# A graph network's attention loop: a second of five products with the edge counts on GpSimd, and the clamp of the other three in VectorE's product

## The chip, the core and the metric

The kernel runs on one core of one Trainium2 chip. The metric is device time in microseconds of one execution, the median of several. The core has TensorE (PE, matrix products), VectorE (DVE), ScalarE (ACT), GpSimd (POOL) and SyncE (SP, which issues DMAs). Each takes its own instructions in order and is held by semaphores.

## The reference

Four layers of a graph network over 3125 nodes of 128 features and 53125 directed edges (both directions and self loops), each behind a layer norm and a relu and added to its input. The change lies in the third, two graph attentions (GAT), the first with two heads, the second with one:

```python
def gat_conv(x, W, att_src, att_dst, bias, src, dst, heads, out_ch, n):
    xw = (x @ W).reshape(n, heads, out_ch)
    a_src = jnp.einsum('nhc,hc->nh', xw, att_src)
    a_dst = jnp.einsum('nhc,hc->nh', xw, att_dst)
    alpha = jax.nn.leaky_relu(a_src[src] + a_dst[dst], NEG_SLOPE)
    amax = jax.ops.segment_max(alpha, dst, num_segments=n)
    ex = jnp.exp(alpha - amax[dst])
    denom = jax.ops.segment_sum(ex, dst, num_segments=n)
    coef = ex / (denom[dst] + EPS)
    msg = coef[:, :, None] * xw[src]
    out = jax.ops.segment_sum(msg, dst, num_segments=n)
    return out.reshape(n, heads * out_ch) + bias
```

## The kernel before

The 3125 nodes are 25 windows (`W`) of 125 (`P`). An early stage counts, for each pair of nodes, the edges between them into `K` (125 x 25 x 3125 values of float16, source nodes in partitions). So an attention is dense: for every source window b and every group g of five destination windows (`GROUP` 5, `GC` 625 columns) the kernel makes a 125x625 block of exp(alpha - max), multiplies it by the counts in `K`, and adds it up over b by matmuls with the block as the stationary side and the projected features as the moving one. A column of ones beside the features gives the denominator. The maximum for each destination is found before that, in a pass over `K` on VectorE (line 1021).

There are three such loops (u = 0, 1, 2: two heads and the second attention). Each has five groups g, each group five rounds q, each round five slots i of a buffer `zs`, so a loop has 125 blocks. A block passes through:

1. line 1043, VectorE, "the minimum": the slot becomes min(AB0 + c(9), AB1), where AB are two rows by destination, spread over the partitions by a DMA, and c(9) is a column of the table `cols`, a scalar for each source. It waits until TensorE has used the block five before it (`z_used`). This is the negated exponent, up to a term by source.
2. line 672, ScalarE, "the clamp": relu(slot + c(10)), with c(10) = -0.2 times the source's score. For pairs joined by an edge it is not negative anyway, up to rounding; for the others it keeps the exponential at 1 or below, so that the product with a count of zero is zero.
3. line 675, ScalarE: exp(-slot), behind a wait for the clamp.
4. the product with the counts: for slot 0 (`POOL_SLOTS`) on GpSimd, line 528; for slots 1 to 4 on VectorE, line 1050.
5. line 1371, TensorE: five float32 matmuls of 125x125 by 125x129 (ten records), in the order of the slots, waiting for `pool_z_ready` at slot 0 and for `z_ready` at the others.

On VectorE the order is written out: the minimum of slot i + 2, then the product of slot i (or nothing, where GpSimd has it). Behind the first round of the next group stands "the division" of the group before (lines 1060 to 1063): it waits for the last matmuls of the group and reads their sums in PSUM, and TensorE waits for it before it writes the next group's. The order there is: minimum of slot 2, division, minimum of slot 3. SyncE's queue carries the rows of `AB` for the group after the next and the outputs.

Of the kernel before, what the change touches and what calls it, by code (L numbers as in the profile page):

```python
# [24 lines left out]
P = 125  # L25
W = N // P
# [12 lines left out]
MSG_ROUNDS, MSG_SLOTS, HALF = 55, 8, 4  # L39
SUM_BANKS = (1, 2, 3, 6)  # L40
MAX_PARTS = ((0, 1600), (1600, N))
POOL_SLOTS = (0,)
GROUP = 5
GROUPS = W // GROUP
GC = GROUP * P
KEEP = 12
BIG = 3.0e38
SLOPE = 0.2
# [7 lines left out]
ALU = mybir.AluOpType  # L56
ACT = mybir.ActivationFunctionType
# [16 lines left out]
def before(stage):  # L74

    n = 0
    for name, rounds in STAGES:
        if name == stage:
            return n
        n += rounds  # L80
    raise KeyError(stage)
# [6 lines left out]
def gnn(nc, a, out):  # L88
    ctx = ExitStack()
    with ctx:  # L90
        def sb(name, shape, dt=f32):
            return ctx.enter_context(nc.sbuf_tensor(name, shape, dt))
# [3 lines left out]
        def sig(name):  # L96

            if name not in sems:
                sems[name] = ctx.enter_context(nc.semaphore(name))
            return sems[name]  # L100
# [20 lines left out]
        K = sb("K", [128, W, NP], f16)  # L121
# [6 lines left out]
        bias = sb("bias", [128, 9, D])  # L128
# [83 lines left out]
        cols = take(14, W)  # L212
        AB = [take(2, GC) for _ in range(2)]
        zs = take(GROUP, GC)
# [247 lines left out]
        def _(pool):  # L462
# [56 lines left out]
            for u in range(3):  # L519
# [4 lines left out]
                for g in range(GROUPS):  # L524
                    with pool.Fori(0, GROUPS) as q:
                        for i in POOL_SLOTS:
                            pool.wait_ge(sig("exp_ready"), q * GROUP + (u * W * GROUPS + g * W + i + 1))
# [6 lines left out]
        def _(act):  # L534
            def copy_round(n, pairs, func=ACT.Copy, **kw):

                act.wait_ge(sig("dense_ready"), n + 1)
                for dst, src in pairs:
                    ins = nc.scalar.activation(dst, src(mm_of(n)), func, **kw)  # L539
                ins.then_inc(sig("dense_copied"), 1)  # L540

            def turned(stage, dst):

                for g in range(GROUPS):
                    copy_round(before(stage) + g,
                               [(dst[:, g * GC:(g + 1) * GC].rearrange("p (w n) -> p w n", w=GROUP), lambda mm: mm[:, 0:GROUP, 0:P])])

            def straight(stage, dst):
                for g in range(GROUPS):
                    copy_round(before(stage) + g, [(dst[0:P, g * GROUP:(g + 1) * GROUP, 0:D], lambda mm: mm[0:P, 0:GROUP, :])])  # L550
# [111 lines left out]
            for u in range(3):  # L662
                if u:

                    act.wait_ge(sig("o_out"), 16 * u * GROUPS)
                copy_round(before(f"rows{u}"), [(yg[0:2 * W].rearrange("p a b -> p (a b)")[:, 0:P],
                                                 lambda mm: mm[0:2 * W, 0, 0:P])])
                def exponential(g, q, c):
                    b = q * GROUP + c

                    act.wait_ge(sig("min_ready"), q * GROUP + (u * W * GROUPS + g * W + c + 1))
                    nc.scalar.activation(zs[0:P, c, :], zs[0:P, c, :], ACT.Relu, bias=cols[0:P, 10, bass.ds(b, 1)])\  # L672
                        .then_inc(sig("held"), 1)
                    act.wait_ge(sig("held"), q * GROUP + (u * W * GROUPS + g * W + c + 1))
                    nc.scalar.activation(zs[0:P, c, :], zs[0:P, c, :], ACT.Exp, scale=-1.0).then_inc(sig("exp_ready"), 1)  # L675

                for g in range(GROUPS):
                    with act.Fori(0, GROUPS) as q:
                        for c in range(GROUP):
                            exponential(g, q, c)  # L680
                if u == 1:
                    for n, (_, other) in enumerate(elus):
                        act.wait_ge(sig("elu_in"), n + 1)
                        nc.scalar.activation(other[0:P], other[0:P], ACT.Exp).then_inc(sig("elu_out"), 1)
                        turned(f"gat_o{n}T", other)
                    straight("gat_x2", xw)
            roots(5)
            for v in range(2):
                with act.Fori(0, GROUPS) as g:
                    for w in range(GROUP):  # L690
                        i = g * GROUP + (v * W + w)
# [9 lines left out]
        def _(dve):  # L701
            v_ = nc.vector
# [3 lines left out]
            def link(ins):  # L706

                done[0] += 1
                ins.then_inc(step, 1)
                dve.wait_ge(step, done[0])  # L710
# [94 lines left out]
            with dve.Fori(0, GCN_ROUNDS) as r:  # L805
# [49 lines left out]
                for j in range(CNT_PER_ROUND):  # L855
                    count_hots(j)
                    half, i = divmod(j, TABLES)
# [113 lines left out]
            c = lambda n: cols[0:P, n, :]  # L971
# [13 lines left out]
            for u in range(3):  # L985
# [47 lines left out]

                v_.tensor_tensor(c(7), c(6), c(1), ALU.subtract)
                v_.tensor_scalar_mul(c(9), c(0), SLOPE - 1.0)
                link(v_.tensor_scalar_mul(c(10), c(0), -SLOPE))
                v_.scalar_tensor_tensor(c(8), c(1), -SLOPE, c(6), ALU.mult, ALU.add).then_inc(sig("ab_made"), 1)

# [7 lines left out]
                def counted(g, q, i):  # L1046

                    if i not in POOL_SLOTS:
                        dve.wait_ge(sig("exp_ready"), q * GROUP + (u * W * GROUPS + g * W + i + 1))
                        v_.tensor_tensor(zs[0:P, i, :], zs[0:P, i, :],  # L1050
                                         K[0:P, bass.ds(q * GROUP + i, 1), g * GC:(g + 1) * GC].rearrange("p a d -> p (a d)"),
                                         ALU.mult).then_inc(sig("z_ready"), 1)

                def divide(g):

# [11 lines left out]
                def minimum_and_counted(g, q, i):  # L1067

                    minimum(g, *((q, i + 2) if i < GROUP - 2 else (q + 1, i + 2 - GROUP)))
                    counted(g, q, i)  # L1070
# [4 lines left out]
                for g in range(GROUPS):  # L1075
                    if g:

                        for i in range(GROUP):
                            minimum_and_counted(g, 0, i)
                            if i == 0:  # L1080
                                divide(g - 1)
                    with dve.Fori(1 if g else 0, GROUPS - 1) as q:
                        for i in range(GROUP):
                            minimum_and_counted(g, q, i)
                    for i in range(GROUP):
                        if i < GROUP - 2:
                            minimum(g, GROUPS - 1, i + 2)
                        elif g < GROUPS - 1:
                            if i == GROUP - 2:
                                dve.wait_ge(*scores_in(u, g + 1))  # L1090
                            minimum(g + 1, 0, i + 2 - GROUP)
                        counted(g, GROUPS - 1, i)
# [48 lines left out]
            for v in range(2):  # L1141
                with dve.Fori(0, GROUPS) as g:
                    n = 0
                    base = done[0]
                    for w in range(GROUP):
                        i = g * GROUP + (v * W + w)
# [36 lines left out]
        def _(pe):  # L1183
# [47 lines left out]
            with pe.Fori(0, GCN_ROUNDS) as r:  # L1231
# [20 lines left out]
                for j in range(CNT_PER_ROUND):  # L1252
                    m = r * CNT_PER_ROUND + j
                    pe.wait_ge(sig("chot_ready"), m + 1)
                    pe.wait_ge(sig("cnt_copied"), m + (1 if j else 2))
                    mmul(PS[0:P, 4 + j % 2, 0:W * Q], slohot[:, j % 2, 0:P], khot[:, j % 2, :], start=True, stop=True)\  # L1256
                        .then_inc(sig("csum_ready"), 1)
                    if j == 0:

                        _, window = nc.values_load_multi_w_load_instructions(  # L1260
                            IK[0:1, bass.ds(r * GCN_STEPS, GCN_STEPS)], engines=[mybir.EngineType.PE], min_val=0, max_val=W - 1,
                            skip_runtime_bounds_check_because="steps' windows lie in this range by their construction")
                    if 2 <= j < 2 + GCN_STEPS:
                        pick(j - 2)
                    if 3 <= j < 3 + GCN_STEPS:
                        add_up(j - 3)
# [81 lines left out]
            for u in range(3):  # L1348
# [12 lines left out]
                def chunk(g, b, i, first, b_round=0):  # L1361


                    by_pool = i in POOL_SLOTS
                    slots = [x for x in range(GROUP) if (x in POOL_SLOTS) == by_pool]
                    q = 0 if isinstance(b, int) else b_round
# [91 lines left out]
```

## Time and profile before

| | us |
|---|---|
| median of three runs | 3701.95 |
| lowest and highest run | 3699.08, 3702.09 |
| span of the profiled execution | 3692.8 |
| PE busy | 1969.2 |
| DVE busy | 2430.3 |
| ACT busy | 1428.9 |
| POOL busy | 1297.0 |

The span is from the first to the last instruction of one profiled execution. The loops of the change run from about 2376 to 2588, 2711 to 2919 and 3122 to 3338 us. Busy time is the sum of instructions' durations, and an instruction that stands still inside the engine counts as busy. Consecutive VectorE instructions overlap by some 0.08 us in the records, so the interval between starts is what they cost in a row. The names in the rows are those of the program's buffers: `U` holds `zs`, `AB` and `cols`, `K` the counts, `PS` is PSUM.

### The profile page before, as it was taken

The page shows a single profiled execution, that of the slowest core. Times are in us where ns is not written, and L with a number is a line of the kernel's source. Part 1 is how long each engine was busy: PE and PEld are TensorE (multiplying, and loading weights), DVE is VectorE, ACT ScalarE, POOL GpSimd, SP SyncE. Part 2 cuts the span into 40 slices and gives each one's busy share as a digit, 9 for nine tenths or more (in the row PEclk, how much of TensorE's full clock was granted, in tenths as well). Part 3 has the DMA queues.
Part 4 walks back from the last instruction along what each step waited for, and adds up shares of the span by engine and source line. Part 5 has one row for each costly group of instructions (what it writes and reads, how often), then busy time and mean ns, then how long its engine had stood idle before and what let it go on. Part 6 is the DMA issues. An engine that isn't in the chain of part 4 may idle for free.

```text
span 3692.8 us, 57694 instructions
## 1 busy us (share of the span) xinstructions
PE 1969.2 (53%) x11848; PEld 1605.7 (43%) x11849; DVE 2430.3 (66%) x5674; ACT 1428.9 (39%) x3083; POOL 1297.0 (35%) x1102
## 2 busy tenths in 40 slices
PE   0355555555555012877778740288058521881977
PEld 0233344333334012666666540177047521771966
DVE  5766676776666014666666665699979767995332
ACT  0254555555555001333333320198058610881101
POOL 2366666666666001767767500011002100110000
PEclk9976776777676556999999975599579865995989
DMA  4355555555554331545555421000000100002001
GB/s 126 73 82 84 84 80 79 81 80 83 84 84 75 113 109 40 139 133 137 136 135 133 105 95 53 14 21 14 21 24 21 30 13 14 21 14 56 0 1 35
DMA packets 229909, 251.37 MB, mean 68 GB/s; under 512 B 20811, under 2 KB 166359, under 8 KB 228361
## 3 DMA queue, kind: packets, MB, share of 16 engines
q1 hardware_dynamic: 151173, 190.99, 16.4%
q0 software_dynamic: 78688, 59.77, 14.4%
q8 instruction: 27, 0.44, 0.1%
q14 instruction: 21, 0.17, 0.0%
HBM read 187.93 MB, written 62.75 MB: 68 GB/s over the span
## 4 chain that ended last, share of the span: by engine, by line
issue 17%; DVE 13%; PE 12%; DMA 9%; POOL 6%; ACT 2%; DVEq 1%; POOLq 0%; ACTq 0%; SPq 0%; PEldq 0%
POOL U L477 5%; DMA U<-p_d,index 5%; PE PS L1400 5%; DVE U L1043 4%; DVE U L1050 4%; PE PS L1371 4%; DMA xw_d<-K 1%; PE PS L1286 1%; DVE U L1021 1%; DMA U<-o_d 1%; ACT U L672 1%; PE PS L1214 1%; DMA U<-rows_d 1%; PE PS L1355 1%; DMA K<-x_d 1%
## 5 line engine op out<-in xcount | busy, mean ns | idle before, releaser
L502 POOL DMA_INDIRECT sum_d<-U,index x440 | 693.0, 1575 | 376.5 <-ACT U L579 287.3
L1371 PE MATMUL PS<-U 125*125 (+1 forms) x3750 | 515.0, 291 | 156.3 <-POOL U L528 84.3
L1371 PEld LDWEIGHTS PS<-U 125*125 125x125 f32 x3750 | 462.6, 198 | 209.0 <-issue 179.9
L1256 PE MATMUL PS<-wts,U 128*125 128x500 f16 x572 | 310.6, 543 | 342.5 <-DVE U L844 336.0
L477 POOL DMA_INDIRECT U<-p_d,index x440 | 425.1, 966 | 192.1 <-issue 100.9
L587 ACT ACTIVATE U<-PS 125x500 f16<-125x500 f32 x572 | 337.2, 589 | 384.0 <-PE PS L1256 362.3
L528 POOL TENSOR_TENSOR U<-U,K 125x625 f32<-125x625 f32 x75 | 116.3, 1551 | 895.3 <-ACT U L675 476.7
L1043 DVE SCALAR_TENSOR_TENSOR U<-U 125x625 f32<-125x625 f32 x375 | 387.6, 1048 | 53.3 <-DMA U<-rows_d 29.2
L852 DVE TENSOR_TENSOR K<-K,U 125x500 f16 x572 | 235.8, 412 | 175.3 <-ACT U L587 171.2
L672 ACT ACTIVATE U<-U 125x625 f32<-125x625 f32 x375 | 302.2, 806 | 82.3 <-DVE U L1043 81.9
L843 DVE TENSOR_SCALAR wts<-keys,U 128x500 f16<-128x500 f16 x572 | 234.6, 410 | 115.3 <-issue 114.8
L1249 PE MATMUL PS<-wts,U 128*128 128x128 f32 x880 | 221.9, 342 | 149.0 <-ACT wts L570 148.9
L1256 PEld LDWEIGHTS PS<-wts,U 128*125 128x125 f16 x572 | 94.3, 165 | 454.5 <-DVE U L844 354.5
L675 ACT ACTIVATE U<-U 125x625 f32<-125x625 f32 x375 | 272.0, 725 | 11.9
L1021 DVE SCALAR_TENSOR_TENSOR U<-K,U 125x1600 f32<-125x1600 f32 (+1 forms) x150 | 263.5, 1841 | 0.0
L539 ACT ACTIVATE U<-PS 128x625 f32<-128x625 f32 (+5 forms) x91 | 44.6, 578 | 533.0 <-PE PS L1357 404.7
L1050 DVE TENSOR_TENSOR U<-U,K 125x625 f32<-125x625 f32 x300 | 239.7, 800 | 9.7 <-ACT U L675 9.7
L1249 PEld LDWEIGHTS PS<-wts,U 128*128 128x128 f32 x880 | 172.4, 243 | 167.2 <-ACT wts L570 163.5
L1400 PE MATMUL PS<-U,K 125*125 125x257 f16 (+1 forms) x1250 | 188.5, 312 | 101.6 <-DVE U L1125 77.3
L1286 PE MATMUL PS<-ident,U 128*128 128x128 f32 x880 | 187.1, 294 | 97.8 <-DMA U<-p_d,index 91.7
L1238 PE MATMUL PS<-U 125*128 x880 | 229.7, 352 | 0.0
L625 ACT ACTIVATE K<-PS,bcol 128x512 f32<-128x512 f32 x110 | 75.6, 687 | 392.7 <-PE PS L1287 392.7
(190 smaller groups left out, 3566.8 us busy)
## 6 DMA issues: line engine op xcount, KB each, us to landing
U<-src_d SPq DMA_DIRECT2D x88, 320.0 KB
K<-pen_d SPq DMA_DIRECT2D x110, 256.0 KB
U<-dl_d SPq DMA_DIRECT2D x88, 312.5 KB
K<-dl_d SPq DMA_DIRECT2D x110, 250.0 KB
U<-rows_d SPq DMA_DIRECT2D x15, 610.4 KB
k_d<-K SPq DMA_DIRECT2D x5, 1562.5 KB
K<-sum_d SPq DMA_DIRECT2D x5, 1562.5 KB
K<-k_d SPq DMA_DIRECT2D x5, 1562.5 KB
```

What stands on the lines that cost most here:

```text
L477: pool.indirect_dma_start(dst, None, rows, bass.IndirectOffsetOnAxis(ap=index, axis=0)).then_inc(sem, 16)
L502: pool.indirect_dma_start(sum_d[t], bass.IndirectOffsetOnAxis(ap=index[:, n:n + 1], axis=0), rows[:, t, :], None, compute_op=ALU.add).then ...
L587: nc.scalar.activation(cnt[0:P, j % 3, :], PS[0:P, 4 + j % 2, 0:W * Q], ACT.Copy)\
L672: nc.scalar.activation(zs[0:P, c, :], zs[0:P, c, :], ACT.Relu, bias=cols[0:P, 10, bass.ds(b, 1)])\
L675: nc.scalar.activation(zs[0:P, c, :], zs[0:P, c, :], ACT.Exp, scale=-1.0).then_inc(sig("exp_ready"), 1)
L1021: v_.scalar_tensor_tensor(macc_att[0:P, d0:d1], K[0:P, bass.ds(b, 1), d0:d1].rearrange("p a d -> p (a d)"), cols[0:P, 2, bass.ds(b, 1)], m ...
L1043: v_.scalar_tensor_tensor(zs[0:P, i, :], AB[g % 2][0:P, 0, :], cols[0:P, 9, bass.ds(q * GROUP + i, 1)], AB[g % 2][0:P, 1, :], ALU.add, ALU ...
L1050: v_.tensor_tensor(zs[0:P, i, :], zs[0:P, i, :], K[0:P, bass.ds(q * GROUP + i, 1), g * GC:(g + 1) * GC].rearrange("p a d -> p (a d)"), ALU ...
L1249: mmul(PS[:, 6 + s % 2, 0:D], src_row[half][:, t * EDGES:(t + 1) * EDGES], picked[:, s % 2, :], start=True, stop=True).then_inc(sig("summe ...
L1256: mmul(PS[0:P, 4 + j % 2, 0:W * Q], slohot[:, j % 2, 0:P], khot[:, j % 2, :], start=True, stop=True)\
L1371: last = mmul(PS[0:P, 3 + w, 0:D + 1], zs[0:P, i, w * P:(w + 1) * P], rows, start=first, stop=False, skip_group_check=True)
L1400: last = mmul(PS[0:P, 3 + w, 0:size], K[0:P, b, bass.ds(g * GC + w * P, P)], hs[0:P, b, 0:size], start=b == 0, stop=b == W - 1)
```

## The change

Slot 3's product goes to GpSimd as well, with clamp and exponential as before. For slots 1, 2 and 4 ScalarE's clamp is left out; its term by source becomes the exponential's bias (a new column c(13), of the other sign), and the product's instruction takes a min with 3e38 first, which turns an infinity into a finite number, so that a count of zero still makes it zero. GpSimd's slots are counted on `held` by their own number now.

```diff
-POOL_SLOTS = (0,)
+POOL_SLOTS = (0, 3)
...
                     act.wait_ge(sig("min_ready"), q * GROUP + (u * W * GROUPS + g * W + c + 1))
-                    nc.scalar.activation(zs[0:P, c, :], zs[0:P, c, :], ACT.Relu, bias=cols[0:P, 10, bass.ds(b, 1)])\
-                        .then_inc(sig("held"), 1)
-                    act.wait_ge(sig("held"), q * GROUP + (u * W * GROUPS + g * W + c + 1))
-                    nc.scalar.activation(zs[0:P, c, :], zs[0:P, c, :], ACT.Exp, scale=-1.0).then_inc(sig("exp_ready"), 1)
+                    if c in POOL_SLOTS:
+                        nc.scalar.activation(zs[0:P, c, :], zs[0:P, c, :], ACT.Relu, bias=cols[0:P, 10, bass.ds(b, 1)])\
+                            .then_inc(sig("held"), 1)
+                        act.wait_ge(sig("held"), q * len(POOL_SLOTS) + ((u * GROUPS + g) * GROUPS * len(POOL_SLOTS)
+                                                                        + POOL_SLOTS.index(c) + 1))
+                        nc.scalar.activation(zs[0:P, c, :], zs[0:P, c, :], ACT.Exp, scale=-1.0).then_inc(sig("exp_ready"), 1)
+                    else:
+                        nc.scalar.activation(zs[0:P, c, :], zs[0:P, c, :], ACT.Exp, bias=cols[0:P, 13, bass.ds(b, 1)], scale=-1.0)\
+                            .then_inc(sig("exp_ready"), 1)
...
                 v_.tensor_scalar_mul(c(9), c(0), SLOPE - 1.0)
+                v_.tensor_scalar_mul(c(13), c(0), SLOPE)
...
-                        v_.tensor_tensor(zs[0:P, i, :], zs[0:P, i, :],
-                                         K[0:P, bass.ds(q * GROUP + i, 1), g * GC:(g + 1) * GC].rearrange("p a d -> p (a d)"),
-                                         ALU.mult).then_inc(sig("z_ready"), 1)
+                        v_.scalar_tensor_tensor(zs[0:P, i, :], zs[0:P, i, :], BIG,
+                                                K[0:P, bass.ds(q * GROUP + i, 1), g * GC:(g + 1) * GC]
+                                                .rearrange("p a d -> p (a d)"), ALU.min, ALU.mult).then_inc(sig("z_ready"), 1)
```

## Rows read from the trace of the kernel before

**Rows 1.** Engines' busy time by stretch: the three loops, and 35 us of the first.

```profile
core 0: us, PE busy (x) PEld busy (x) DVE busy (x) ACT busy (x) POOL busy (x), PEclk, DMA share, GB/s
2376.40:2588.00 211.60, 167.23 (x1210) 151.24 (x1210) 194.39 (x249) 185.55 (x252) 38.94 (x25) 0.92 0.06 18
...
2711.50:2919.00 207.50, 165.50 (x1208) 148.40 (x1209) 197.90 (x249) 179.01 (x247) 38.68 (x25) 0.93 0.06 18
...
3122.00:3338.00 216.00, 171.75 (x1250) 153.55 (x1250) 203.35 (x258) 183.18 (x251) 38.71 (x25) 0.93 0.06 18
...
2394.00:2429.00 35.00, 29.34 (x220) 27.09 (x218) 30.03 (x39) 34.11 (x45) 5.91 (x4) 0.93 0.03 10
```

**Rows 2.** Waits in the second loop: who waited for whom, total, times, longest us.

```profile
ACT U L672 <- DVE U L1043: 33.2, 19, 9.9
...
DVE U L1050 <- ACT U L675: 1.0, 1, 1.0
```

**Rows 3.** VectorE's minima of the second loop as a group: busy us, mean ns, idle before.

```profile
L1043 DVE SCALAR_TENSOR_TENSOR U<-U 125x625 f32<-125x625 f32 x124 | 129.4, 1058 | 17.1 <-DMA U<-rows_d 9.7 <-PE PS L1371 7.3
```

**Rows 4.** VectorE's instructions in order of time, a steady round of loop two: start, length.

```profile
2777.20 2.67 DVE L1043 SCALAR_TENSOR_TENSOR U<-U 125x625 f32<-125x625 f32 x2
2779.80 0.80 DVE L1050 TENSOR_TENSOR U<-U,K 125x625 f32<-125x625 f32 x1
2780.52 0.86 DVE L1043 SCALAR_TENSOR_TENSOR U<-U 125x625 f32<-125x625 f32 x1
2781.30 0.80 DVE L1050 TENSOR_TENSOR U<-U,K 125x625 f32<-125x625 f32 x1
...
2785.02 1.90 DVE L1043 SCALAR_TENSOR_TENSOR U<-U 125x625 f32<-125x625 f32 x1
```

**Rows 5.** GpSimd's instruction in the same round.

```profile
2777.57 1.64 POOL L528 TENSOR_TENSOR U<-U,K 125x625 f32<-125x625 f32 x1 [6.95 <-ACT U L675]
```

**Rows 6.** In order of time around the second boundary of loop two, VectorE, then GpSimd.

```profile
2800.65 0.86 DVE L1043 SCALAR_TENSOR_TENSOR U<-U 125x625 f32<-125x625 f32 x1
2802.37 0.17 DVE L1060 TENSOR_SCALAR scal<-PS 125x5 f32<-125x5 f32 x1 [0.86 <-PEq L1387]
...
2804.10 0.86 DVE L1043 SCALAR_TENSOR_TENSOR U<-U 125x625 f32<-125x625 f32 x1
...
2800.72 2.04 POOL L528 TENSOR_TENSOR U<-U,K 125x625 f32<-125x625 f32 x1 [5.87 <-ACT U L675]
```

**Rows 7.** The chain that ended last: the divisions of loop two, first and last.

```profile
2762.08 1.39 DVE U L1063 x5
...
2885.21 1.40 DVE U L1063 x5
```

**Rows 8.** ScalarE's instructions in order of time, a steady round.

```profile
2774.36 0.80 ACT L672 ACTIVATE U<-U 125x625 f32<-125x625 f32 x1
2775.20 0.72 ACT L675 ACTIVATE U<-U 125x625 f32<-125x625 f32 x1
2775.83 0.80 ACT L672 ACTIVATE U<-U 125x625 f32<-125x625 f32 x1
```

**Rows 9.** The start of loop two, all engines, in order of time.

```profile
2721.36 1.28 POOL L528 TENSOR_TENSOR U<-U,K 125x625 f32<-125x625 f32 x1 [124.70 <-issue]
...
2725.42 0.87 DVE L1043 SCALAR_TENSOR_TENSOR U<-U 125x625 f32<-125x625 f32 x1 [7.30 <-PE PS L1371]
```

**Rows 10.** Lines by themselves: count, then shortest, median and longest ns.

```profile
L1179 DVE SCALAR_TENSOR_TENSOR U<-U,K x5: 824/825/825, 3671.9 to 3678.3; 125x640 f32<-125x640 f32 x5
...
L1178 DVE TENSOR_TENSOR U<-U,bias x5: 818/820/827, 3671.0 to 3677.4; 125x640 f32<-125x640 f32 x5
...
L1036 DVE TENSOR_SCALAR U<-U x3: 168/168/170, 2366.4 to 3112.9; 125x25 f32<-125x25 f32 x3
```

**Rows 11.** TensorE's line 1371 behind a division, by stretch: us, busy (records), granted clock, DMA share, GB/s.

```profile
2767.50:2770.75 3.25, 3.25 (x32) 1.00 0.04 13
2763.50:2767.40 3.90, 3.88 (x20) 0.56 0.26 68
```

## The prediction

> **What bounds the kernel now.** The change touches only the three attention loops, so I read the stretches of those loops first, then the waits in them, then single instructions. The loops take 211.6, 207.5 and 216.0 us of the span, and in each VectorE is busy 92 to 95% of the time, ScalarE 85 to 88%, GpSimd under a fifth [rows 1]. With two engines that high the reader must ask which of them waits. In the second loop VectorE waits 17.1 us ahead of its minimum, all of it in the start of the loop (9.7 us for the rows' DMA, 7.3 us for the first matmuls), and 1.0 us for ScalarE; ScalarE itself waits for VectorE's minimum [rows 2, 3]. From the second round on VectorE is issued back to back. So the round of five slots lasts as long as VectorE's five minima, four products and what it loses to GpSimd.
>
> That loss is to be seen in single instructions. A product is followed by the next VectorE instruction after 0.72 us (2779.80 to 2780.52), a minimum after 0.78 us (2780.52 to 2781.30) [rows 4]. GpSimd's product began at 2777.57 and lasted 1.64 us [rows 5]. Two minima were issued from 2777.20 on, and the product behind them began at 2779.80: 2.60 us, where two minima alone take 1.56 [rows 4]. VectorE thus stood still for 1.04 us while it counts as busy, and was released 0.2 us before GpSimd's record ends. Over the second loop the 124 minima last 1058 ns in the mean [rows 3] against 0.86 us undisturbed: 24.6 us lost. Of the 25 GpSimd products in that loop one falls into the start and one beside the division, so 23 made this: 1.07 us each. A product on GpSimd costs VectorE more than the 0.72 us that it saves it.
>
> Check of the model: a round is 5 x 0.78 + 4 x 0.72 + 1.07 = 7.85 us. A group is five rounds and one division, which occupies VectorE from 2802.37 to 2804.10, 1.7 us [rows 6]: 41.0 us. The divisions begin at 2762.08, ..., 2885.21, four of them, so 41.04 us apart [rows 7]. The model holds.
>
> **The change part by part.**
>
> *The second product goes to GpSimd.* VectorE sheds, in each of 75 rounds (3 loops, 5 groups, 5 rounds) one product of 0.72 us and takes on one more standstill of 1.07 us: +0.35 us a round, 26.2 us in all. Could the second standstill be cheaper? GpSimd's product needs the slot's exponential, ready some 1.5 us after its minimum (relu issued every 1.47 us with the exponential between) [rows 8]. Laid out by hand from these intervals, the new round runs minimum 2, minimum 3, product 1, minimum 4, product 2, minimum 0, minimum 1, product 4. Slot 3's exponential is ready while product 2 runs, so minimum 0 stands still; slot 0's is ready just after minimum 2 is issued, so minimum 3 does. Every instruction there reads two SBUF tensors, as the delayed ones of now, so both standstills are paid. The bounds of a standstill are 1.03 us (a whole instruction of 1.90) and 1.28 us, what GpSimd's product takes undisturbed [rows 9]; I take the mean, 1.07. A second one that costs nothing is possible only if it falls on idle VectorE time, which the steady round doesn't have.
>
> The Trainium skill (SBUF — State Buffer, "Who interferes with whom") says that a VectorE instruction with two SBUF inputs and a GpSimd instruction that reads SBUF exclude each other, the second blocking fully for the whole of the first. The row agrees in kind; in size it shows 1.04 us of the 1.28. By the whole instruction the step would be 0.56 us a round, 42 us in all.
>
> *Where the new standstill is free.* (1) The first round of each loop. GpSimd's first product begins only at 2721.36, and VectorE is idle for 7.3 us until its result is used [rows 9]. Slot 3's product then runs at once after slot 0's, on idle VectorE time, and VectorE is spared its own: -0.72 instead of +0.35, three times, -3.2 us. (2) The boundary of groups. Slot 0's product will now start just after minimum 2 is issued and so run beside the wait for the last matmuls and the division, which read PSUM. That has happened already: GpSimd's 2.04 us at 2800.72 delayed nothing, but the division began 0.86 us after its minimum's end [rows 6]. The wait (0.86 to 0.94 by the layout) takes the place of a standstill of 1.07: about -0.1 us, 12 times, -1.2 us. (3) The first group of loop 0: in 35 us VectorE is busy only 30.0 [rows 1], as the latency from minimum to matmul decides there; four rounds' 0.35 go into that idle time, -1.4 us.
>
> *The clamp leaves ScalarE* for slots 1, 2 and 4. ScalarE's round falls from 5 x 1.47 = 7.3 us to 7.3 - 3 x 0.74 = 5.1 us [rows 8]. It was not what the round waited for, so this gives nothing, beyond some of the idle time named under (3). Slots 0 and 3 keep their clamp and its wait.
>
> *The product gets a min with a constant.* The nearest pair of rows: at 125x640 the form with an immediate (L1179) takes 825 ns, the plain two-tensor one (L1178) 820 [rows 10]. So I cost it at nothing. The bounds: 0 and the 0.06 us by which the minimum's interval, with its scalar read from a column, exceeds the product's [rows 4]. That would be 3 x 75 x 0.06 = 13.5 us.
>
> *The new column c(13)* is one 25-element instruction per loop, of the kind that lasts 0.168 us (L1036) [rows 10], unlinked, some 0.1 us each on the path: +0.3 us.
>
> *Waits.* TensorE now waits for GpSimd at slots 0 and 3; slots 1, 2, 4 queue behind. VectorE's minimum of a slot waits until TensorE has used its previous content. TensorE needs 3.25 us for 32 matmul records at full clock and 3.90 for 20 at half [rows 11], so 1.0 to 1.1 us or 2.0 us for a slot's ten. By the layout slot 3's matmuls end some 1.7 us before its minimum wants the buffer (the tightest, slot 0, 1.2 us), and the stretch at half clock behind a division, two slots long, still leaves 0.7 us. At nothing then; if that cover is gone, each missing us is paid in each round. The DMAs of the loop are issued on counts of minima and divisions and carry a sixteenth of the DMA capacity [rows 1]; they only shift along.
>
> Sum: 26.2 - 3.2 - 1.2 - 1.4 + 0.3 = +20.7 us. The profiled execution's span is 3692.8 us and would become 3713.5. The median of the runs, 3701.95, is 9.2 us above this span; I carry that over: 3722.7, say 3723 us.
>
> **The rivals.**
>
> *The standstill is larger, or the product dearer.* With GpSimd's whole 1.28 us for the new product, or the min at 0.06 us, or both: +35 to +50 us, 3737 to 3752. For it: a mean of 1.07 where the one shown is 1.04 says that some are longer. Against: the pair of L1179 and L1178, and that the mean already contains them. Chance 0.13.
>
> *GpSimd's result comes too late for TensorE*, and the minimum waits for its buffer. Its place is minimum 3 and minimum 0 of the next round. GpSimd's product lasted up to 2.04 us from its start [rows 6]. It decides once the product is over 1.2 us later than laid out; then 0.3 to 0.6 us more a round, 3745 to 3770. A case of its own in the same place is a clock that stays at half within a group: ten matmuls of 2.0 us make 10.2 us a round, 2 us over the 8.2, so +150 us. Against it: the clock is 0.92 to 0.93 of full in the loops now [rows 1], and the layout gives TensorE about the same work in about the same pauses. Chance 0.07 together.
>
> *Faster: ScalarE is the real limit, or the new product finds VectorE idle.* For it: ScalarE at its own pace, 7.3 us, is only 0.5 us under the round, and if the second GpSimd product costs VectorE nothing a round loses 0.72 us, 54 us in all: 3648. It decides from the point where a standstill costs less than 0.72 us. Against: VectorE has no idle in a steady round, and 23 of 25 products cost it 1.07. Chance 0.07.
>
> *No change that can be told* (a measurement here tells about 0.2%, 7.4 us): more of the new standstills than I count fall beside divisions, starts and waits, one in two rather than one in eight. 3700 to 3709. Chance 0.09.
>
> **How the numbers follow.** The forecast, VectorE bound with both standstills paid, has 0.64, with its own range 3712 to 3738: up to the dearer min (+13.5 us), down to standstills of 1.03 us (-3 us) with some 8 us more of them hidden. With the first two rivals on the slow side, slower by over 0.2% has 0.84, within 0.2% 0.09, faster 0.07. The range that leaves out at most 2 in 10 goes from 3705 (the upper half of no change) to 3748 (most of the first rival).
>
> **What would show it.** Right: GpSimd products 150, each 1.3 to 2.0 us; minima in their mean up from 1.06 to about 1.24 us (0.86 and 48 standstills of 1.07 over 125 minima), since nearly all standstills fall on them; products near 0.80 us; divisions 42.6 us apart instead of 41.0; ScalarE's busy time down by 225 x 0.80 = 180 us without any gain; VectorE's idle time as low as now. Wrong: idle time of VectorE ahead of a minimum in steady rounds (the second rival), products of 0.86 us (the first), or divisions under 41 us apart, which would overturn the reading of what bounds the loop.

## The result: 20 us slower, as forecast

The changed kernel takes 3722.0 us in the median of four runs (3718.5 to 3725.9), the kernel before 3702.0; the ratio is 1.0057, with a 95% interval from 1.0043 to 1.0071. The forecast was 3723. One run of the experiments, 4326.9 us with the clamp kept, fell into a slower state of the chip and is left out of that median.

The page of the changed kernel has 150 GpSimd products instead of 75, and shows where the time is. Its lines 1049 and 1056 are the minimum and the product on VectorE (1043 and 1050 before), 528 is the product on GpSimd, 1377 the matmuls, 677 the exponential behind a clamp and 679 the one without. The groups have busy time, mean ns, and the idle time before them:

```profile
L528 POOL TENSOR_TENSOR U<-U,K 125x625 f32<-125x625 f32 x150 | 230.9, 1540 | 814.8 <-issue 418.2
...
L1049 DVE SCALAR_TENSOR_TENSOR U<-U 125x625 f32<-125x625 f32 x375 | 443.1, 1209 | 57.0 <-PE PS L1377 28.6
```

In the second loop alone, the stretch that answers to [rows 3] (the group view by form):

```profile
L1049 DVE SCALAR_TENSOR_TENSOR U<-U 125x625 f32<-125x625 f32 x125 | 149.6, 1225 | 19.1 <-DMA U<-rows_d 9.6 <-PE PS L1377 9.5
L1056 DVE SCALAR_TENSOR_TENSOR U<-U,K 125x625 f32<-125x625 f32 x75 | 60.6, 808 | 0.5 <-ACT U L679 0.5
```

The minimum's mean rises from 1058 to 1225 ns; nothing about the minimum itself has changed. The engines' busy time over the three loops, from the first minimum to the last division:

```profile
core 0: us, PE busy (x) PEld busy (x) DVE busy (x) ACT busy (x) POOL busy (x), PEclk, DMA share, GB/s
2386.10:2612.10 226.00, 170.42 (x1250) 155.29 (x1250) 205.93 (x236) 139.34 (x180) 77.52 (x50) 0.92 0.05 17
2728.40:2951.80 223.40, 171.04 (x1250) 154.44 (x1250) 207.42 (x235) 133.58 (x175) 76.39 (x50) 0.93 0.05 17
3148.50:3371.70 223.20, 171.10 (x1250) 154.32 (x1250) 207.51 (x237) 134.81 (x176) 77.01 (x50) 0.93 0.05 17
```

The stretches of [rows 1] end up to 7 us short of the last division, so the same cut for the kernel before:

```profile
2376.40:2595.30 218.90, 172.36 (x1250) 155.80 (x1250) 199.31 (x261) 188.22 (x255) 38.94 (x25) 0.92 0.05 18
2711.50:2926.60 215.10, 170.91 (x1250) 153.24 (x1250) 203.03 (x260) 181.95 (x250) 38.68 (x25) 0.93 0.05 18
3123.10:3338.80 215.70, 171.75 (x1250) 153.55 (x1250) 204.16 (x261) 183.18 (x251) 38.71 (x25) 0.93 0.05 18
```

ScalarE drops from some 85% to some 60% of the stretch and GpSimd doubles, while VectorE stays at 91 to 93% (91 to 95% before). With three products of its own in a round instead of four VectorE's busy time would have had to fall, but it rose by 3 to 7 us a loop: its instructions stand still longer.

A steady round, VectorE's instructions in order of time and then GpSimd's, to be read against [rows 4] and [rows 5]:

```profile
2790.93 0.80 DVE L1056 SCALAR_TENSOR_TENSOR U<-U,K 125x625 f32<-125x625 f32 x1
2791.65 0.86 DVE L1049 SCALAR_TENSOR_TENSOR U<-U 125x625 f32<-125x625 f32 x1
2792.43 0.80 DVE L1056 SCALAR_TENSOR_TENSOR U<-U,K 125x625 f32<-125x625 f32 x1
2793.15 2.77 DVE L1049 SCALAR_TENSOR_TENSOR U<-U 125x625 f32<-125x625 f32 x2
2795.84 0.80 DVE L1056 SCALAR_TENSOR_TENSOR U<-U,K 125x625 f32<-125x625 f32 x1
2796.56 2.67 DVE L1049 SCALAR_TENSOR_TENSOR U<-U 125x625 f32<-125x625 f32 x2
2799.16 0.80 DVE L1056 SCALAR_TENSOR_TENSOR U<-U,K 125x625 f32<-125x625 f32 x1
```

```profile
2792.91 1.56 POOL L528 TENSOR_TENSOR U<-U,K 125x625 f32<-125x625 f32 x1 [2.57 <-ACT U L677]
2797.03 1.54 POOL L528 TENSOR_TENSOR U<-U,K 125x625 f32<-125x625 f32 x1 [2.55 <-ACT U L677]
```

From product to product, 2790.93 to 2799.16, is a whole round: 8.23 us with two pairs of minima of 2.69 and 2.60 us, where 1.56 would do, so standstills of 1.13 and 1.04 us, each beside a GpSimd product. VectorE isn't idle once between them.

The span of the profiled execution rose by 31.3 us (3692.8 to 3724.1), more than the median. The first minimum of the first loop starts at 2386.2 instead of 2376.4 us: 9.8 us of that lie ahead of everything that was changed, 9.3 of them before the last scatter of the first layer (1201.1 against 1210.4 us). The profiled execution of before was a quick one: in the other eight traces the first minimum starts between 2379.4 and 2386.2 us. From the first minimum to the last division's end the three loops take 225.8, 223.2 and 223.0 us where they took 218.8, 214.9 and 215.6: 22.7 us more.

### The profile page after: what moved, and what is told of

Read it like the earlier page. It is cut to its first block, busy times and chain, and to the rows that moved or that the text cites. A ratio compares the mean times of both kernels' runs of the same rounds, so it can differ in the third digit from the quotient of the medians.

```text
span 3724.1 us, 57724 instructions
## 1 busy us (share of the span) xinstructions
PE 1972.1 (53%) x11848; PEld 1611.9 (43%) x11849; DVE 2445.6 (66%) x5602; ACT 1282.4 (34%) x2858; POOL 1411.2 (38%) x1177
## 4 chain that ended last, share of the span: by engine, by line
issue 16%; DVE 13%; PE 11%; DMA 8%; POOL 7%; ACT 3%; DVEq 1%; POOLq 0%; ACTq 0%; PEldq 0%; SPq 0%
POOL U L477 6%; DVE U L1049 5%; PE PS L1406 5%; DMA U<-p_d,index 4%; DVE U L1056 3%; PE PS L1377 2%; ACT U L679 2%; DMA xw_d<-K 1%; DMA U<-o_d 1%; DVE U L1026 1%; ACT U L673 1%; PE PS L1292 1%; PE PS L1220 1%; DMA U<-rows_d 1%; PE PS L1361 1%
## 5 line engine op out<-in xcount | busy, mean ns | idle before, releaser
L528 POOL TENSOR_TENSOR U<-U,K 125x625 f32<-125x625 f32 x150 | 230.9, 1540 | 814.8 <-issue 418.2
L1049 DVE SCALAR_TENSOR_TENSOR U<-U 125x625 f32<-125x625 f32 x375 | 443.1, 1209 | 57.0 <-PE PS L1377 28.6
L1406 PEld LDWEIGHTS PS<-U,K 125*125 x1250 | 165.5, 137 | 124.8 <-issue 102.2
L1361 PE MATMUL PS<-ident,U 125*125 125x125 f32 x75 | 21.2, 447 | 374.2 <-DVE U L1026 363.4
L1244 PEld LDWEIGHTS PS<-U 125*128 125x128 f32 x880 | 196.3, 250 | 34.6 <-issue 5.1
```

The lines of the kernel that those rows point to most:

```text
L1049: v_.scalar_tensor_tensor(zs[0:P, i, :], AB[g % 2][0:P, 0, :], cols[0:P, 9, bass.ds(q * GROUP + i, 1)], AB[g % 2][0:P, 1, :], ALU.add, ALU ...
L1244: mmul(PS[:, 2 + s % 2, 0:D], dst_hot[half][0:P, t * EDGES:(t + 1) * EDGES], HN[0:P, bass.ds(window[s], 1), :].rearrange("p a d -> p (a d) ...
L1406: last = mmul(PS[0:P, 3 + w, 0:size], K[0:P, b, bass.ds(g * GC + w * P, P)], hs[0:P, b, 0:size], start=b == 0, stop=b == W - 1)
```

## The experiments

The theory is the prediction's: VectorE sets the round, and each GpSimd product makes it stand still for some 1.07 us, against 0.72 us that the product costs on VectorE. The rivals: GpSimd does relieve VectorE and something else is lost; ScalarE is the limit; the min makes the product dearer.

### One part at a time: the slot alone

The kernel before with the second slot moved, clamp and plain products kept:

```diff
-POOL_SLOTS = (0,)
+POOL_SLOTS = (0, 3)
```

> Slot 3's product on GpSimd as in the changed kernel, but the clamp stays on ScalarE for all five slots and the products stay plain. Standstill theory (VectorE stands still about 1.07 us for each GpSimd product and is what the round waits for): as the changed kernel, 3722 us, within 5 us, since ScalarE's round of 7.3 us is still under VectorE's 8.2. Rival (leaving out the clamp is worth something, so that the change hides a larger loss): 3730 us or more.

Measured: 3727.9 us in the median of three runs, ratio 1.007 (1.005 to 1.009). The 6 us over the changed kernel stand between the two expectations, and the intervals of the two ratios overlap. The loops of its trace, measured as above, take 675.3 us against 672.0: 3.3 us more, 1.3 of them in the first group of the first loop. The moved slot alone makes the loss; leaving out the clamp gives back a few us at most.

### The other part alone: clamp out, one slot on GpSimd

```diff
-POOL_SLOTS = (0, 3)
+POOL_SLOTS = (0,)
```

The edit is made in the changed kernel.

> GpSimd keeps slot 0 only; slots 1 to 4 lose the clamp and get the min in the product. Standstill theory: VectorE's round stays 7.85 us, 3702 us, within 5 us. Rival one (the min makes the product 0.06 us dearer): 4 x 75 x 0.06 = 18 us, 3720. Rival two (ScalarE is the limit): faster than before by 10 us or more.

Measured over ten runs: 3700.5 us, ratio 0.9991 (0.9982 to 1.0001). No change. Both rivals fall: the products with the min have a median of 0.798 us in its trace, the plain ones 0.798 before, and ScalarE, with four of its ten instructions in a round gone, brings at most a few us: in the trace the loops take 647.0 us against 649.3, and the first group of the first loop alone is 2.9 us shorter.

### No product on GpSimd

The same kernel with `POOL_SLOTS = ()`, and GpSimd's loops left out:

```diff
-POOL_SLOTS = (0, 3)
+POOL_SLOTS = ()
...
-                for g in range(GROUPS):
+                for g in range(GROUPS if POOL_SLOTS else 0):
                     with pool.Fori(0, GROUPS) as q:
```

> No product on GpSimd: VectorE does all five, with the min, and ScalarE has no clamp at all. Standstill theory: a round of 5 x 0.78 + 5 x 0.72 = 7.5 us instead of 7.85, so -26 us in 75 rounds, of which some 2 us go back into waits at divisions; and the 6 to 7 us by which GpSimd's first product of each loop comes late are gone, three times, -20 us: 3658 us (3650 to 3670). Rival (GpSimd's product really relieves VectorE of 0.72 us): 75 x 0.72 = +54 us, less the 20 us of the starts: 3736.

Measured: 3653.1 us, ratio 0.9873 (0.9856 to 0.9889), the fastest here of those that compute the whole result. VectorE does five products instead of three and the kernel is 69 us faster than the changed one, 49 us faster than the one before. The groups of its page:

```profile
L1049 DVE SCALAR_TENSOR_TENSOR U<-U 125x625 f32<-125x625 f32 x375 | 323.7, 865 | 29.3 <-DMA U<-rows_d 28.5 <-PE PS L1377 0.8
L1056 DVE SCALAR_TENSOR_TENSOR U<-U,K 125x625 f32<-125x625 f32 x375 | 300.9, 804 | 0.8 <-ACT U L679 0.8
```

The minimum is back at 865 ns with no exception, the wait for the first matmuls has shrunk to 0.8 us, and the rest of the idle time is the rows' DMA. The round, from VectorE's instructions in order of time, is 7.5 us to the hundredth (2749.82 to 2757.32):

```profile
2749.82 0.80 DVE L1056 SCALAR_TENSOR_TENSOR U<-U,K 125x625 f32<-125x625 f32 x1
2750.54 0.87 DVE L1049 SCALAR_TENSOR_TENSOR U<-U 125x625 f32<-125x625 f32 x1
...
2757.32 0.81 DVE L1056 SCALAR_TENSOR_TENSOR U<-U,K 125x625 f32<-125x625 f32 x1
```

### No product on GpSimd, clamp kept

The kernel before with `POOL_SLOTS = ()`, and GpSimd's loops left out as above.

> No product on GpSimd, the clamp on ScalarE for all five slots, plain products (the kernel before with an empty list of GpSimd slots). Standstill theory: ScalarE's round of 7.3 us is just under VectorE's 7.5, so nearly the kernel without the clamp: 3660 us, up to 10 us more since the two engines now run almost level and the start of a loop has more to get through. Rival (ScalarE is the limit): far above the kernel without the clamp, 3690 or more.

Measured: 3658.7 us, ratio 0.9884 (0.9867 to 0.9900). So with ScalarE's round at 7.3 us against VectorE's 7.5, the clamp costs 5.6 us, nearly all in the first group of the first loop, 47.3 us long against 41.7; later divisions are 39.45 us apart in both kernels, and the last of each loop 38.65. ScalarE is not what the round waits for even here, where it comes nearest, with that one group as the exception:

```profile
L1043 DVE SCALAR_TENSOR_TENSOR U<-U 125x625 f32<-125x625 f32 x375 | 323.7, 864 | 30.6 <-DMA U<-rows_d 29.0 <-PE PS L1371 1.7
L672 ACT ACTIVATE U<-U 125x625 f32<-125x625 f32 x375 | 305.2, 814 | 41.6 <-DVE U L1043 41.3 <-issue 0.2
L1050 DVE TENSOR_TENSOR U<-U,K 125x625 f32<-125x625 f32 x375 | 301.2, 804 | 6.6 <-ACT U L675 6.6
```

In the first group of the first loop ScalarE loads a table of functions in each round, and in no other group; the line by itself has the loads' shortest, median and longest ns and their first and last start:

```profile
L672 ACT ACT_TABLE_LOAD x5: 1283/1283/1283, 2382.6 to 2417.6; - x5
```

With 1.28 us of load ScalarE's round is 8.7 us there, more than VectorE's 7.5: the loads are 8.74 us apart, and VectorE's product waits for the exponential five times, 5.1 us of the 6.6. With the clamp left out the loads remain but are 7.0 to 7.5 us apart, VectorE's pace. That is where the clamp's 5.6 us come from.

### GpSimd writes but doesn't read

The changed kernel with GpSimd's product replaced by a fill, which leaves slots 0 and 3 out of the sums:

```diff
-                            nc.gpsimd.tensor_tensor(zs[0:P, i, :], zs[0:P, i, :],
-                                                    K[0:P, bass.ds(q * GROUP + i, 1), g * GC:(g + 1) * GC]
-                                                    .rearrange("p a d -> p (a d)"), ALU.mult).then_inc(sig("pool_z_ready"), 1)
+                            pool.sem_inc(sig("pool_seen"), 1)
+                            pool.memset(zs[0:P, i, :], 0.0).then_inc(sig("pool_z_ready"), 1)
```

> The changed kernel with GpSimd's product in slots 0 and 3 replaced by a fill of the slot with zeros, so those slots' share of the sums is left out. GpSimd then writes 625 columns but reads none. Standstill theory (VectorE's two-input instructions stand still because both read SBUF): no minimum over 0.9 us, a round of 5 x 0.78 + 3 x 0.72 = 6.1 us, 2.1 us less than now in 75 rounds: about 3565 us. Rival (any GpSimd instruction on SBUF stops VectorE): two standstills a round remain, shorter by as much as the fill is shorter than the product, and the time stays above 3620 us.

Measured: 3568.4 us in one run. The groups of its trace, minimum and fill:

```profile
L1048 DVE SCALAR_TENSOR_TENSOR U<-U 125x625 f32<-125x625 f32 x375 | 314.4, 865 | 38.2 <-DMA U<-rows_d 28.3 <-PE PS L1376 9.6
L529 POOL MEMSET U<- 125x625 f32 x150 | 92.8, 619 | 797.9 <-ACT U L676 797.9
```

and one fill beside two minima, GpSimd's instruction and VectorE's:

```profile
2695.15 0.62 POOL L529 MEMSET U<- 125x625 f32 x1 [2.44 <-ACT U L676]
```

```profile
2695.43 1.65 DVE L1048 SCALAR_TENSOR_TENSOR U<-U 125x625 f32<-125x625 f32 x2
2696.99 0.81 DVE L1055 SCALAR_TENSOR_TENSOR U<-U,K 125x625 f32<-125x625 f32 x1
```

150 fills of 619 ns, and the minimum's mean stays at 865 ns: the pair at 2695.43 takes its 1.56 us with the fill in its first part. No minimum of the 375 is over 0.88 us. A GpSimd instruction of the same width on the same buffer, at the same place in the order, which only writes and is half as long, delays nothing. What it doesn't separate is whether one read operand on GpSimd would do as two.

That the time meets the 3565 us expected is partly luck. A fill doesn't start late as the first product of a loop does: in the second loop the first fill begins 2.7 us behind the first minimum, the changed kernel's first product 10.0 us. Three times this is 22 us that the expectation left out. Against it, the divisions are 33.7 us apart on average and not 5 x 6.1 + 1.7 = 32.2, since with the fills VectorE waits for TensorE around each of them, 0.86 us ahead of the division itself.

### The first product of a loop paid for ahead

The kernel before, with one 1-column product on GpSimd right behind the all-reduce:

```diff
+                pool.memset(scal[0:P, 15:16], 0.0).then_inc(sig("warm"), 1)
+                pool.wait_ge(sig("warm"), 2 * u + 1)
+                nc.gpsimd.tensor_tensor(scal[0:P, 15:16], scal[0:P, 15:16], scal[0:P, 15:16], ALU.mult).then_inc(sig("warm"), 1)
```

> The kernel before, with one 1-column product on GpSimd right behind the all-reduce of each loop, long before the loop starts. Nothing else is changed. Theory: the 7 us by which GpSimd's first product of a loop comes late are a cost of its first product behind the all-reduce, and are now paid beside VectorE's pass over the counts: VectorE's wait of 7.3 us falls to 1 us or less, three times, so 3702 - 20 = 3682 us. Rival (it waits for something in the loop itself, or the cost returns when the loop is entered): 3702 us, with the same wait of 7.3 us.

Measured: 3681.1 us, ratio 0.9947 (0.9930 to 0.9964). The start of its second loop, to be read against [rows 9]:

```profile
2715.29 0.72 ACT L678 ACTIVATE U<-U 125x625 f32<-125x625 f32 x1
...
2716.20 1.60 POOL L531 TENSOR_TENSOR U<-U,K 125x625 f32<-125x625 f32 x1 [107.91 <-ACT U L678]
...
2720.57 0.87 DVE L1046 SCALAR_TENSOR_TENSOR U<-U 125x625 f32<-125x625 f32 x1 [0.61 <-PE PS L1374]
```

The product starts 0.2 us behind its exponential, and VectorE's wait of 7.3 us is 0.6 us, with 0.5 us more ahead of the next minimum. The wait itself is now in front of the small product, whose line by itself shows it (its instructions, then idle us, times):

```profile
L525 POOLq MODIFY_POOL_CONFIG  x6: 82/83/83, 2226.2 to 3003.8; - x6
L525 POOL TENSOR_TENSOR scal<-scal x3: 183/1074/1371, 2235.8 to 3010.7; 125x1 f32<-125x1 f32 x3
  issue: 24.7, 3
```

That is 8.2 us each on average, over 100 us ahead of each loop. So the late start is a cost of the first product that follows the all-reduce, and explains 21 us of the 44 by which the kernel without GpSimd products, clamp kept, beats the one before. Its shorter rounds explain the other 23, where 26 were expected, less some 2 at the divisions. The 49 us of the kernel that has no clamp either hold the clamp's 5.6 as well.

The Trainium skill (GPSIMD Engine Reference, "Instruction dispatch") says that the first call to a freshly loaded function pays some 6 us for loading its code, with no instruction of its own in the profile. The trace agrees in kind, with 6.9 to 9.5 us. In the kernel before two MODIFY_POOL_CONFIG records stand on GpSimd's queue 6.9 us ahead of the late product:

```profile
L528 POOLq MODIFY_POOL_CONFIG  x2: 11/11/11, 2714.4 to 2714.4; - x2
```

With the small product they stand ahead of that one, and none ahead of the products of the loops; with fills there is none at all, and no late start. Four more such pairs in the first group of each loop of before cost nothing, so the records alone are not the cost. No run here shows that the time goes into loading code.

### Three slots on GpSimd

```diff
-POOL_SLOTS = (0, 3)
+POOL_SLOTS = (0, 2, 4)
```

> The changed kernel with slots 0, 2 and 4 on GpSimd, and so three standstills and two products a round. Standstill theory: 5 x 0.78 + 2 x 0.72 + 3 x 1.07 = 8.55 us a round, 0.35 us more than the changed kernel in 75 rounds: 26 us, less a few hidden: 3745 us (3740 to 3752). Rival (GpSimd's results come too late for TensorE as its products get close to each other): over 3765 us, with VectorE waiting for TensorE in steady rounds.

Measured: 3749.1 us (3747.1 and 3751.2), ratio 1.013 (1.0109 to 1.0150): 27 us over the changed kernel, as forecast. Slots on GpSimd against time, the late start taken out of the kernels that have it (21 us, measured with one slot only, the run above): 0 slots 3653, 1 slot 3679, 2 slots 3701, 3 slots 3728, all without the clamp where VectorE has the product. Each slot costs 22 to 27 us, near the 26 of 75 x (1.07 - 0.72). In its page the minimum stands at 1399 ns, the product, now two in five, at 817:

```profile
L1049 DVE SCALAR_TENSOR_TENSOR U<-U 125x625 f32<-125x625 f32 x375 | 510.0, 1399 | 65.5 <-PE PS L1377 37.1 <-DMA U<-rows_d 28.1
```

## Why the prediction was right, step by step

*What bounds the loop* was right: VectorE sets the steady round in all seven experiments with the intervals 0.78 and 0.72 us read ahead, from 6.1 us a round (the fills) to 8.55 (three slots). The first group of the first loop is the exception, below. The lengths that the prediction gives for the loops before, 211.6, 207.5 and 216.0 us, are those of its stretches; to the last division's end the loops took 218.8, 214.9 and 215.6. No term of the sum rests on them.

*The second standstill* was right in kind and size: 1.07 us forecast. In the changed kernel's trace 132 of 150 GpSimd products delay a VectorE instruction: 124 minima by 1.06 us in the mean, and 8 products by 0.77. The forecast had nearly all on minima. The other 18 products, six in each loop, delay nothing: they stand in the first round and beside the divisions. The mean of 1225 ns in the second loop compares with the 1.24 us forecast. The value between the bounds was the right choice: by GpSimd's whole 1.28 us the change would have cost some 37 us.

*The Trainium skill's rule* (SBUF — State Buffer, "Who interferes with whom") says that two SBUF inputs on VectorE and a reading GpSimd instruction exclude each other, while a GpSimd instruction that only writes doesn't contend. The fills show the second half of it in this kernel, with 865 ns for the minimum.

*The boundary of groups* went as laid out. GpSimd's product of slot 0 falls beside the wait and the division, and delays nothing:

```profile
2821.24 0.86 DVE L1049 SCALAR_TENSOR_TENSOR U<-U 125x625 f32<-125x625 f32 x1
...
2821.70 1.63 POOL L528 TENSOR_TENSOR U<-U,K 125x625 f32<-125x625 f32 x1 [2.56 <-ACT U L677]
2822.95 0.17 DVE L1066 TENSOR_SCALAR scal<-PS 125x5 f32<-125x5 f32 x1 [0.86 <-PEq L1393]
```

The wait is 0.86 us, as in [rows 6], at nearly every boundary now.

*The distance of the divisions* was forecast as 42.6 us. The chain of the second loop has them, against [rows 7], at

```profile
2780.32 1.40 DVE U L1069 x5
2823.38 1.38 DVE U L1069 x5
2866.45 1.38 DVE U L1069 x5
2909.08 1.38 DVE U L1069 x5
```

which is 42.9 us on average, 0.3 more; the last one of each loop, with no next group behind it, comes after 41.2. Part of the first distance is a small miss in *the waits*: I costed TensorE's stretch at half clock behind a division at nothing, with 0.7 us to spare. In the group behind the first division that stretch is three slots long and not two: TensorE's granted clock is 0.50 to 0.54 in each 2 us from 2781.8 to 2787.8 us, and 1.00 in the 2 us behind. Two minima wait 0.21 and 0.23 us for it:

```profile
2788.32 0.87 DVE L1049 SCALAR_TENSOR_TENSOR U<-U 125x625 f32<-125x625 f32 x1 [0.21 <-PE PS L1377]
2789.43 1.58 DVE L1049 SCALAR_TENSOR_TENSOR U<-U 125x625 f32<-125x625 f32 x1 [0.23 <-PE PS L1377]
```

The second distance is as long without such a wait, and its excess isn't explained.

*The start of a loop* was costed a little too well. GpSimd's two products did run back to back on idle VectorE time, as said:

```profile
2738.44 2.54 POOL L528 TENSOR_TENSOR U<-U,K 125x625 f32<-125x625 f32 x2 [124.89 <-issue]
...
2742.50 0.87 DVE L1049 SCALAR_TENSOR_TENSOR U<-U 125x625 f32<-125x625 f32 x1 [8.29 <-PE PS L1377]
...
2744.10 0.87 DVE L1049 SCALAR_TENSOR_TENSOR U<-U 125x625 f32<-125x625 f32 x1 [0.73 <-PE PS L1377]
```

But the product that VectorE was spared there left it to run into another wait for TensorE, of 0.73 us, as long as the product: in this loop a good part of the 0.72 us saved was lost again. The third loop had 0.56 us of that wait before and 0.62 now, and there the saving stayed. From the first minimum to the first division the three loops took 0.1, 1.4 and 0.7 us more, 2.2 in all, where the terms of the sum make 1.4. From there to the end they took 20.6 us more, where the sum makes 19.0. So the sum is 2.3 us short in the loops: 20.4, without the 0.3 of the new column, against 22.7.

*The min and the clamp* at nothing: right, by the run with the clamp out and one slot on GpSimd (0.9991). Of the few us of the clamp, 3.3 in the loops with two slots on GpSimd and 5.6 in the time with none, 1.3 and nearly all fall in the first group of the first loop, where (3) of the prediction expected some. But (3) gave the wrong reason. It is not the latency from minimum to matmul that decides there: ScalarE does, busy 34.11 of the 35 us in [rows 1], as it loads a table of 1.28 us in each of the five rounds, in the kernel before too. The change took the clamp out of these rounds, which brought ScalarE under VectorE's pace, and put the second standstill in its place; the group is 0.1 us longer than before. That the term came out near its size is luck.

*ScalarE's busy time* fell from 1428.9 to 1282.4 us, 146.5 and not 180. The 0.80 us that the prediction took for a clamp is its duration, and consecutive instructions overlap; the exponential with the bias is also longer than the one behind a clamp, 0.82 against 0.72 us.

*The span outside.* I carried 9.2 us from the span to the median as if they lay around the span. The changed kernel's profiled run shows 3724.1 us of span in 3725.9 us of time, 1.8 us; the rest of the 9.2 was the quick first layer of the one profiled execution. The forecast of the median isn't touched by it, the forecast of the span (3713.5) is, by 10.6 us.

*The number.* The median came within 1 us of the forecast. That is closer than the measurement tells, since its interval reaches from 16 to 26 us, and closer than the sum is in the loops.

## What to carry to other kernels

An engine's busy time can hold standstill: before moving work off a full engine, compare an instruction's mean with its shortest, and look at what ran on the other engine in the long ones. A product moved from VectorE to GpSimd is worth it only if it costs VectorE less by standing still than it did by running; here it was 1.07 against 0.72 us, and in the steady rounds the first slot on GpSimd was as much of a loss as the second. Where an engine's first instruction of a kind comes late behind an instruction of another kind, as GpSimd's product behind the all-reduce here, try a small one issued ahead: here it took the lateness off the path. And where one stretch of a loop is longer than the others, look for instructions that only it has, as the table loads here.

## What the runs showed of the hardware beyond the expected

A GpSimd product of 1.28 us that reads two SBUF operands holds up a two-input VectorE instruction for 1.04 to 1.13 us in a steady round (1.06 in the mean of 124); a fill of the same 125x625 elements, 0.62 us, not at all. The first product on GpSimd behind an all-reduce over partitions starts about 7 us late, in each of the three loops; issued ahead, it gave back 21 us in all.
